# Gates' stage: two magnitude sums made in conditioning, Pool's shifts and the second rows' maxima regrouped, and more dummy products in attention's first pairs

## The edit

The load of the raw weights is reordered: wo and the first half of up come ahead of the three gate weights. ScalarE sums their magnitudes at the end of its sums in conditioning, and two of the four sums of the gates' stage are left. ScalarE scales and shifts wo and the whole of up (before: half of up), Pool only down (before: the other half of up and down). TensorE runs 20 dummy transposes before it turns chunk 0. For chunk 0, the weights' scales are made after the first of three maxima, not the second. For chunk 1, Pool weighs the rows for w = 2 without a wait for the signs, VectorE takes that maximum first and weighs w = 0 and 1 itself (before: Pool had w = 1). The later rows 2 and 3 are made and read between the two chunks, in banks 0 and 1, ahead of chunk 1's turns; 4 to 6 stay behind it. The last elementwise work on i and f waits for fewer reads in chunk 1. In attention, each unit ahead of the last pair has a dummy product of 512 columns, not each second one.

```diff
--- before.py
+++ after.py
@@ -97,6 +97,7 @@
 
 ARENA = 33600
 RAW_AT = ARENA - WL_COLS
+EARLY_PARTS = 2
 W0_GATES = ("wi", "wf", "wg")
 W0_REST = ("wo", "up", "down")
 W0_RAW = {"wo": 0, "up": KD * D, "wi": 9 * KD * D, "wf": 10 * KD * D, "wg": 11 * KD * D, "down": 3 * T * D}
@@ -201,13 +202,13 @@
         "ident_ready", "ones_ready", "row_step", "cols_ready", "c_quant", "c_turned")
     absum, scales_mm, scales, shifted, ternary, sides = S("absum", "scales_mm", "scales", "ada_shifted", "ternary", "sides")
     w_absum, w_sums_mm, w_shifted, x_var = S("w_absum", "w_sums_mm", "w_shifted", "x_var")
-    dve_absum, bias_in, shift_ready = S("dve_absum", "bias_in", "shift_ready")
+    dve_absum, bias_in, shift_ready, early_sums = S("dve_absum", "bias_in", "shift_ready", "early_sums")
     SMALL = ["wa0", "wa1", "wa2", "wa3"]
     piece = 2 * OUT6
     pieces = ADA["wa4"][1] // piece
     small_w_in = S(*(f"ada_in_{n}" for n in SMALL))
     wa4_in = S(*(f"wa4_in{j}" for j in range(pieces + 1)))
-    raw_in = dict(zip(W0, S(*(f"raw_in{i}" for i in range(len(W0))))))
+    raw_in = dict(zip([*W0, "up_rest"], S(*(f"raw_in{i}" for i in range(len(W0) + 1)))))
     dve_chain = m.dve_chain
     a = Arena(m.arena)
     n_small = ADA["wa4"][0]
@@ -319,15 +320,21 @@
                 sp.dma_start(big[i][:, 0:tail.start], io["ada_w"][:, at:at + tail.start]).then_inc(wa4_in[LAST].sem, 16)
                 sp.dma_start(big[i][:, tail], io["ada_w"][:, at + tail.start:at + piece]).then_inc(wa4_in[pieces].sem, 16)
             sp.wait_ge(*ternary.upto(len(SMALL)))
+
+            def raw_weight(name, lo, hi, done=None):
+                at = W0[name][0]
+                sp.dma_start(w_small[:, W0_RAW[name] + lo:W0_RAW[name] + hi],
+                             io["w0"][:, at + lo:at + hi]).then_inc(raw_in[done or name].sem, 16)
+
+            raw_weight("wo", 0, W0["wo"][1])
+            raw_weight("up", 0, W0["up"][1] // 2)
             for name in W0_GATES:
-                at, n = W0[name]
-                sp.dma_start(w_small[:, W0_RAW[name]:W0_RAW[name] + n], io["w0"][:, at:at + n]).then_inc(raw_in[name].sem, 16)
+                raw_weight(name, 0, W0[name][1])
             at, n = VECS["L0_ba4"]
             sp.dma_start(ba4, io["vecs"][at:at + n].partition_broadcast(P)).then_inc(bias_in.sem, 16)
             sp.dma_start(m.own_flags[:, :], io["own"]).then_inc(flags_in.sem, 16)
-            for name in W0_REST:
-                at, n = W0[name]
-                sp.dma_start(w_small[:, W0_RAW[name]:W0_RAW[name] + n], io["w0"][:, at:at + n]).then_inc(raw_in[name].sem, 16)
+            raw_weight("up", W0["up"][1] // 2, W0["up"][1], "up_rest")
+            raw_weight("down", 0, W0["down"][1])
             sp.wait_ge(*row_step.upto(STEPS["wa3", "squares"] + 1))
             load_weight_rows(sp, m, io, 0, rows_in)
             sp.wait_ge(*rows_in.upto(16))
@@ -429,6 +436,11 @@
             big_sum(4, wa4_in[4], 4, slice(0, piece))
             big_sum(5, wa4_in[LAST], LAST, slice(0, tail.start))
             big_sum(6, wa4_in[pieces], LAST, act_tail)
+            for n, (name, cols) in enumerate((("wo", W0["wo"][1]), ("up", W0["up"][1] // 2))):
+                act.wait_ge(*raw_in[name].upto(16))
+                nc.scalar.activation(spare[1][:, 0:cols], w_small[:, W0_RAW[name]:W0_RAW[name] + cols], ACT.Abs,
+                                     accum_out=m.rest_sums[:, n:n + 1]).then_inc(early_sums.sem, 1)
+                act.wait_ge(*early_sums.upto(n + 1))
             for i in range(LAST):
                 big_signs(i)
             for i, (raw, w) in enumerate(gate_w):
@@ -559,6 +571,7 @@
                 nc.vector.tensor_scalar(big[i], big[i], wscale[:, 4:5], MAGIC, ALU.mult, ALU.add).then_inc(shifted.sem, 1)
 
             def side(to, bound, compare):
+                dve.wait_ge(*early_sums.upto(EARLY_PARTS))
                 nc.vector.tensor_scalar(to, big[LAST], wscale[:, 4:5], bound, ALU.mult, compare).then_inc(sides.sem, 1)
 
             def before_product(tag):
@@ -742,8 +755,8 @@
 
     def __init__(self, nc, m, S, a, junk):
         self.nc, self.m, self.junk = nc, m, junk
-        self.small, self.scale = a.f32(8), a.f32(4)
-        self.raw_in = dict(zip(W0, S(*(f"raw_in{i}" for i in range(len(W0))))))
+        self.small, self.scale = m.rest_sums, a.f32(4)
+        self.raw_in = dict(zip([*W0, "up_rest"], S(*(f"raw_in{i}" for i in range(len(W0) + 1)))))
         self.absum, self.sums_mm, self.scales, self.shifted, self.ternary = S(
             "w_absum", "w_sums_mm", "w_scales", "w_shifted", "rest_ternary")
         self.shifted_far, = S("w_shifted_far")
@@ -755,15 +768,15 @@
         return self.m.arena[:, at:at + n]
 
     def magnitudes(self, act):
-        for n, (i, at) in enumerate(self.parts):
-            act.wait_ge(*self.raw_in[W0_REST[i]].upto(16))
-            act.wait_ge(*self.absum.upto(n))
+        for n, (i, at) in list(enumerate(self.parts))[EARLY_PARTS:]:
+            act.wait_ge(*self.raw_in[W0_REST[i] if at == 0 else "up_rest"].upto(16))
+            act.wait_ge(*self.absum.upto(n - EARLY_PARTS))
             w = self.raw(W0_REST[i])
             w = w[:, at:min(at + self.SUM_COLS, w.shape[1])]
             self.nc.scalar.activation(self.junk[:, 0:w.shape[1]], w, ACT.Abs, accum_out=self.small[:, n:n + 1]).then_inc(self.absum.sem, 1)
 
     def sums(self, pe, bank):
-        pe.wait_ge(*self.absum.upto(len(self.parts)))
+        pe.wait_ge(*self.absum.upto(len(self.parts) - EARLY_PARTS))
         for n, (i, at) in enumerate(self.parts):
             mm = self.nc.tensor.matmul(self.m.ps[:, bank + i:bank + i + 1], self.m.ones[:, :], self.small[:, n:n + 1],
                                        start=(at == 0), stop=(n + 1 == len(self.parts) or self.parts[n + 1][1] == 0))
@@ -780,8 +793,8 @@
         dve.wait_ge(*self.scales.upto(1))
         ch.mark(self.nc.vector.tensor_scalar(mean[:, 3:6], mean[:, 3:6], 1.0 / 127, None, ALU.mult))
 
-    NEAR = [("wo", 0, 1), ("up", 0, 2)]
-    FAR = [("up", 1, 2), ("down", 0, 1)]
+    NEAR = [("wo", 0, 1), ("up", 0, 1)]
+    FAR = [("down", 0, 1)]
 
     def piece(self, name, part, of):
         n = W0[name][1] // of
@@ -810,7 +823,7 @@
                                   bias=self.m.unshift[:, :]).then_inc(self.ternary.sem, 1)
 
     def close(self, S):
-        S.close(w_absum=len(self.parts), w_sums_mm=1, w_scales=1, w_shifted=len(self.NEAR), w_shifted_far=len(self.FAR))
+        S.close(w_absum=len(self.parts) - EARLY_PARTS, w_sums_mm=1, w_scales=1, w_shifted=len(self.NEAR), w_shifted_far=len(self.FAR))
 
 
 class LaterParams:
@@ -1028,13 +1041,15 @@
 
 
 
-    BESIDE = 2
+    BESIDE, BEFORE = 2, 4
     REST_SUMS = 5 * BANK
     FILLS = [("rows", n) for n in range(6)] + [("row", j) for j in range(BESIDE)]
-    FILLS += [("rows", n) for n in range(6, 12)] + [("row", j) for j in range(BESIDE, 7)]
+    FILLS += [("rows", n) for n in range(6, 12)] + [("row", j) for j in range(BEFORE, 7)]
     slot_of = {x: n for n, x in enumerate(FILLS)}
 
     def fill_bank(x):
+        if x[0] == "row" and BESIDE <= x[1] < BEFORE:
+            return (x[1] - BESIDE) * BANK
         return (6 + slot_of[x] % 2) * BANK
 
     def wait_free(eng, x):
@@ -1043,6 +1058,13 @@
         if n >= 0:
             what, j = FILLS[n]
             eng.wait_ge(*{"rows": ints_ready, "row": later.read}[what].upto(j + 1))
+
+    ORDER = [(0, 1, 2), (2, 0, 1)]
+    POOLED = [(1, 2), (2,)]
+    assert CH == len(ORDER)
+
+    def pooled_before(c):
+        return len([w for n in range(c) for w in POOLED[n]])
 
     def rows_of(c):
         return u_of[:, 1 - c % 2]
@@ -1085,19 +1107,18 @@
                 nc.vector.scalar_tensor_tensor(ve[:, p, :], rec[:, p, 0, :], 1e-8, mv[:, p, :, 1], ALU.add,
                                                ALU.add).then_inc(var_ready.sem, 1)
 
-                if c == 1:
-                    dve.wait_ge(*rest.ternary.upto(4))
                 if c >= 2:
                     dve.wait_ge(*turned.upto(6 * (c - 1)))
-                link(nc.vector.tensor_tensor(u[:, 0, :, :], mx[:, p, :, :], over_tiles(norm[0]), ALU.mult))
-                for w in range(3):
-                    if w == 2 and c == 0:
+                for w in ORDER[c]:
+                    if w in POOLED[c]:
+                        dve.wait_ge(*weighted.upto(pooled_before(c) + POOLED[c].index(w) + 1))
+                    else:
+                        if c == 1:
+                            dve.wait_ge(*rest.ternary.upto(3))
+                        link(nc.vector.tensor_tensor(u[:, w, :, :], mx[:, p, :, :], over_tiles(norm[w]), ALU.mult))
+                    mark(nc.vector.tensor_reduce(am[:, p, w, :], u[:, w, :, :], AX.X, ALU.max, apply_absolute_value=True))
+                    if w == 0 and c == 0:
                         rest.weight_scales(dve, REST_SUMS)
-                    if w == 2 and c:
```

(31 more changed lines are left out.)

## The program it belongs to

```python
def _weight_quant(w):
    scale = 1.0 / jnp.clip(jnp.mean(jnp.abs(w)), 1e-05)
    return jnp.clip(jnp.round(w * scale), -1, 1) / scale

def _bitlinear(x, w, nw, b=None):
    xn = x * jax.lax.rsqrt(jnp.mean(jnp.square(x), axis=-1, keepdims=True) + 1e-08) * nw
    xq = _act_quant(xn)       # 127 / max|xn| of the row, rounded
    return xq @ _weight_quant(w).T

mx = _layernorm(x) * (1 + sc_msa[:, None, :]) + s_msa[:, None, :]
i = _bitlinear(mx, wi, ni)
f = jax.nn.sigmoid(_bitlinear(mx, wf, nf))
i = jax.nn.silu(i) * (1 - f)
o = _hgrn_scan(i, f)
g = _bitlinear(mx, wg, ng)
o = _rmsnorm(o, gn, 1e-05) * jax.nn.silu(g)
attn_out = _bitlinear(o, wo, no_)
```

## The kernel as it stood

| what | value |
|---|---|
| device time, median of 3 runs | 918.49 us (917.56 to 920.27) |
| the profiled execution, its own time | 916.91 us |
| its span, slowest core (core 7) | 915.3 us, mean granted clock 0.869 |
| cores 0, 2, 4 | 914.3, 912.5, 912.6 us; clock 0.899, 0.877, 0.878 |
| cores 1, 3, 5, 6 | 906.4, 907.3, 906.3, 906.6 us; clock 0.904, 0.904, 0.902, 0.906 |
| busy, core 7 | TensorE 680.5, VectorE 663.5, ScalarE 537.3, Pool 258.0 us |

### Its profile

The page is one execution under the profiler, slowest core; times in us unless marked ns, Lnnn a source line. Parts: engine busy times, 40 slices in busy tenths (PEclk is TensorE's granted clock), DMA queues, the critical chain, the costliest instruction groups (busy, mean ns, idle before and its releaser), DMA issues. The chain is left out here.

```text
span 915.3 us, 16896 instructions; the slowest of 8 cores (906.3 to 915.3 us)
## 1 busy us (share of the span) xinstructions
PE 680.5 (74%) x5297; PEld 348.4 (38%) x5297; DVE 663.5 (72%) x1374; ACT 537.3 (59%) x686; POOL 258.0 (28%) x247
## 2 busy tenths in 40 slices
PE   1224674244779999999975896899999998565885
PEld 0112333122536433333333384643333334344474
DVE  3568867777675899999617567599999962887632
ACT  4867862136833388777871633347777787254422
POOL 1122326436644004000002744300440000354443
PEclk9657796557978899999996997999999999788898
DMA  8994000031033101000002102410100000211000
GB/s 250 338 325 145 40 1 1 0 102 48 1 105 110 36 2 36 2 2 1 2 2 83 66 2 97 123 42 2 37 2 2 1 2 2 81 70 42 0 1 12
DMA packets 18469, 50.78 MB, mean 55 GB/s; under 512 B 3904, under 2 KB 10957, under 8 KB 15950
## 3 DMA queue, kind: packets, MB, share of 16 engines
q1 hardware_dynamic: 18376, 49.70, 16.9%
q10 hardware_dynamic: 8, 0.00, 0.0%
HBM read 45.16 MB, written 4.47 MB: 54 GB/s over the span
## 5 line engine op out<-in xcount | busy, mean ns | idle before, releaser
L2889 ACT ACTIVATE arena<-ps 128x1024 f32<-128x1024 f32 x256 | 247.9, 1023 | 75.2 <-PE ps L2743 74.6
L2837 DVE TENSOR_REDUCE arena<-ps 128x1 f32<-128x512 f32 x448 | 276.0, 683 | 12.2 <-PE ps L2713 10.3
L2759 PE MATMUL ps<-arena 128*32 128x256 f32 x2048 | 158.6, 390 | 3.5 <-issue 1.3
L2713 PE MATMUL ps<-arena 48*128 48x512 bf16 x480 | 153.2, 386 | 2.4 <-DVE arena L2834 2.2
L2743 PE MATMUL ps<-arena 49*128 49x512 bf16 x512 | 114.5, 381 | 4.7 <-ACT arena L2889 4.3
L2713 PEld LDWEIGHTS ps<-arena 48*128 48x128 bf16 x480 | 41.6, 94 | 122.2 <-issue 118.3
L2042 POOL TENSOR_TENSOR arena<-arena,neghalf 128x4 f32<-128x4 f32 (+1 forms) x12 | 16.9, 1407 | 238.9 <-DVE arena L2008 130.5
L162 ACT ACT_TABLE_LOAD x15 | 19.2, 1283 | 97.2 <-PEq L2975 21.4
L2176 PE MATMUL ps<-arena,w 128*128 128x512 bf16 (+1 forms) x244 | 61.4, 417 | 14.0 <-DVE arena L2168 13.3
L2759 PEld LDWEIGHTS ps<-arena 128*32 128x32 f32 x2048 | 43.4, 108 | 69.6 <-issue 64.3
L2675 POOL COPY arena<-arena 128x64 f32<-128x64 f32 x64 | 11.6, 237 | 164.4 <-PE ps L2759 164.2
(11 more groups left out here) (391 smaller groups left out, 1222.0 us busy)
## 6 DMA issues: line engine op xcount, KB each, us to landing
arena<-in_ada_w SPq DMA_DIRECT2D x6, 1536.0 KB, 22.3
arena<-in_w SPq DMA_DIRECT2D x7, 1024.0 KB, 10.9
arena<-qk SPq DMA_DIRECT2D x72, 64.0 KB, 2.2
qk<-arena SPq DMA_DIRECT2D x16, 256.0 KB, 2.4
arena<-in_cond_w SPq DMA_DIRECT2D x1, 3584.0 KB, 14.1
arena<-in_w SPq DMA_DIRECT2D x3, 768.0 KB, 6.9
arena<-in_w SPq DMA_DIRECT2D x1, 2048.0 KB, 22.8
arena<-in_ada_w SPq DMA_DIRECT2D x1, 1792.0 KB, 10.5
```

The source lines that it names most:

```text
L2713: return nc.tensor.matmul(m.ps[:, bank:bank + BANK], q_st[rows, s, j // 2, q * P:(q + 1) * P], k_st[rows, s, j // 2, half * BANK:(half + 1 ...
L2759: mm = nc.tensor.matmul(m.ps[32 * j:32 * j + 32, PV_BANK + cols.start:PV_BANK + cols.stop], v_st[:, h // 2 % 2, t, j, :], prob[:, step % S ...
L2837: nc.vector.tensor_reduce(maxes[:, h % 2, col, half:half + 1], m.ps[:, bank:bank + BANK], AX.X, ALU.max).then_inc(maxed.sem, 1)
L2889: nc.scalar.activation(prob[:, step % SLOTS, 2 * r:2 * r + 2, :].rearrange("p j n -> p (j n)"), m.ps[:, (2 + 2 * r) * BANK:(4 + 2 * r) * B ...
```

## Measured

New time over old: 0.9933, so faster.

| | before | after |
|---|---|---|
| device time, median | 917.56 us (7 runs) | 914.08 us (7 runs) |
| ratio, 95% interval | | 0.9933 (0.9903 to 0.9962) |
| profiled execution | 916.91 us | 914.83 us |
| spans of the cores | 906.3 to 915.3 us | 900.4 to 913.3 us |
| core 7: span, mean granted clock | 915.3 us, 0.869 | 913.3 us, 0.870 |

The ratio leaves out runs in which one die ran at a lower clock throughout; one of the seven after (956.44 us) is such a run. By the ratio the kernel is 6.1 us faster (3.5 to 8.9 us); the two medians lie 3.5 us apart.

The account below looks back on a forecast made before the run. The prediction took the gates' path to run through ScalarE first, and the slow cores' clock to matter in attention's pairs. Sum: 918.5 - 2.7 (gates' stage) - 1.5 (half a chance of the clock held) = 914.3 us, range 908.5 to 919.5.

Parts of the forecast that it names:

- The dummies hold TensorE's clock: Attention's first pairs: doubled dummies bring slow cores 3 to 4 us nearer the others; half a chance, counted as -1.5 us.
- 2.5 us was feared: First pairs of both layers: at the lower clock the doubled dummies add up to 2.5 us; slower overall had chance 0.13.
- Early sums hidden in conditioning: Conditioning: two sums, some 2.9 us, leave the gates' stage for ScalarE's idle 5.95 us before 62.85 us, costing nothing.
- ScalarE gives most of it back with up's second half: Gates' stage: shifting and signing all of up adds about 1.9 us; ScalarE's signs end near 99.3 us, as before.
- Chunk 1's integers start as before, near 119 us: Gates' stage: rows 2 and 3, 2 x 2.9 us of TensorE, take up VectorE's lead; start near 119 us (before 118.93).
- The gain comes at the end of the stage: Gates' end: three rows behind the gates, not five; last product near 133.5 us, not 136.38; stage about -2.7 us.
- Pool's shorter shift frees VectorE: Gates' stage: with Pool's shift shorter, VectorE's maxima of chunk 1 end about 3 us earlier.

## Review

### Why the prediction came out right in its sum, and where its steps were off

The prediction was 914.3 us, from 2.7 us less in the gates' stage and 1.5 us less in attention's pairs, 4.2 us in all. The median was 914.08 us, with a ratio of 0.9933 (0.9903 to 0.9962) to the kernel before, that is 6.1 us less (3.5 to 8.9 us). That 914.3 and 914.08 lie so close is partly luck: the sum started at 918.5 us, and over more runs the kernel before took 917.56 us.

**The main cause.** Two parts of the change make the kernel faster, each measured by itself. With the doubled dummies alone it took 0.9949 of the time before (0.9922 to 0.9977): they keep TensorE's clock from falling in the first pairs, where it fell to 0.50 in 14 of 48 stretches without them and in none of 80 with them. With everything but them it took 0.9957 (0.9928 to 0.9986): the gates' stage is 4.0 us shorter, of which 2.6 us are left at the first pairs. Together they give 0.9933, a smaller gain than the product of the two (0.9906), with intervals that allow either. The two differ in kind. Averaged over the runs, the dummies took 1.1 us from the mean of the eight cores' spans and 4.8 us from the slowest, the other edits 3.8 us from the mean and 3.7 us from the slowest. Which of them is the larger in the kernel's time is not settled.

**The dummies hold TensorE's clock: right, but under-sized.** The prediction gave them half a chance of 3 to 4 us and counted 1.5 us. With a dummy for each second unit, the clock fell to 0.50 in 14 of 48 stretches (8 cores, two layers, three kernels: 2 of 16 before the change, 6 of 16 with the new gates' stage, 6 of 16 with the early sums alone), and the stretch from the first pair to the first turn took 15.8 to 16.6 us, not 12.7 to 13.2 us. With a dummy for each unit none of 80 stretches fell (at most 13.1 us), and VectorE stayed busy 4.00 of 4 us, so the dummies were free. Since eight cores count by the slowest and any of them may fall, the chance that matters is that of the worst core, not of one. Alone the dummies measured 4.7 us (2.1 to 7.2 us). What twice the dummies cost at the lower clock (2.5 us was feared) no run shows, since none of the 80 stretches had it.

The page "TensorEngine Tiling (Array Packing)" of the Trainium skill, section "Key Properties", says that tiles of TensorE work on their own, in parallel. That fits the trace: in the pairs at the full clock 7 products of 48 rows and 512 columns, on two groups of rows, fit into 1.22 us (core 7 of the changed kernel, from 290.05 us), while single products there start 0.22 us apart where they follow each other on the same rows.

**Early sums hidden in conditioning: right.** The prediction said that the sums of wo and half of up fall into ScalarE's 5.95 us of idle time. They did: the second waited 1.97 us for its load, 1.36 us of idle time were left, and the signs behind started at 62.88 us, not 62.85 us.

**ScalarE gives most of it back with up's second half: right.** Its shifts took 4.33 us in place of 2.62 us (1.9 us more was said), and the signs ended at 98.8 us (99.4 us before).

**Chunk 1's integers start as before, near 119 us: only where the clock held.** On core 7 they started at 120.93 us, since chunk 0's gate products ahead of them took 4.91 us, not 2.78 us. On core 4, where these took 2.78 us, they started at 117.2 us. Counted from the first work on x that is 40.0 us on core 7 and 37.2 us on core 4; before the change it was 38.0 us on core 7.

**The gain comes at the end of the stage: the right number with a step missing, and wrong as the reason for the kernel's time.** The prediction gave the 2.7 us to two rows of products moved from behind the gates to between the chunks. By its own count two such rows take 5.8 us of TensorE (2 x 2.9 us); it took off 2.9 us and named nothing that stops the rest. The trace names it: the last product waited 2.44 us (0.55 us before) for ScalarE, which read chunk 1's gates until 133.0 us. Chunk 1's gate products started 1.0 us late and the part behind them was 3.7 us shorter; that the last product started at 133.71 us (133.5 us was said) is the sum of two terms that the prediction had otherwise. With the two rows put back the stage's median rose from 53.4 to 56.1 us, so they are worth 2.7 us of it. But the kernel was then no slower: 0.9892 (0.9855 to 0.9928). The stretch that follows was 2 us shorter, since six of eight cores, not two, went through it without one more fall of TensorE's clock. In the four profiled kernels with the rows between the chunks 29 of 32 cores had the lower clock there and took 147.7 us or more for the stretch, in the four with the rows behind the gates 11 of 32; all others took at most 146.3 us. Why the place of the rows does this is open. From the first work on x to the pairs it took 202.1 us with the rows put back, 201.7 us as changed, 204.3 us before.

**What carries the gates' part is the early sums together with the rest of the regrouping.** With all four sums back in the gates' stage the way from the first work on x to the pairs was 204.3 us, the whole gain gone. With the early sums alone, in the old order of VectorE, it was 203.4 us, and the stage gained 1.0 us only (57.4 to 56.4 us). VectorE made the scales behind two maxima, 9.7 us after its first work on x (10.8 us before). Made after the first maximum, in the changed kernel, they came after 8.6 us. That this order is what lets the 2.9 us less of sums count is read from these times; no run changed the order alone.

**Pool's shorter shift frees VectorE: right, but a small part of the 3 us.** VectorE and Pool of core 7, before and then after:

```profile
92.44 3.92 POOL L800 TENSOR_SCALAR arena<-arena 128x2048 f32<-128x2048 f32 x2 [0.90 <-DVE arena L779]
...
94.54 1.86 DVE L1105 TENSOR_SCALAR arena<-arena 128x12 f32<-128x12 f32 x1
```

```profile
89.22 2.35 POOL L1156 TENSOR_TENSOR arena<-arena,srow 128x1024 f32<-128x1024 f32 x1
...
90.25 1.34 DVE L794 TENSOR_SCALAR wmean<-wmean 128x3 f32<-128x3 f32 x1
...
91.56 1.97 POOL L813 TENSOR_SCALAR arena<-arena 128x2048 f32<-128x2048 f32 x1
...
94.29 0.17 DVE L1126 TENSOR_SCALAR arena<-arena 128x12 f32<-128x12 f32 x1
```

An operation on 12 columns took 1.86 us before, ending when Pool's 3.92 us of shifts did; it took 0.17 us after, at 94.3 us, when Pool's shift had been over since 93.5 us. The section "SBUF: two separate sides" of the page "SBUF — State Buffer" of the Trainium skill says that VectorE and Pool share a pair of ports that one of them holds for a whole instruction. The trace agrees: 1.86 against 0.17 us for the same work. But the scales, made earlier, ran into the same thing: one of their operations took 1.34 us (0.17 us before) and ended with Pool's weighing at 91.6 us. So 0.5 us is the net gain here. Chunk 1's maxima ended 3.4 us earlier (111.0 us, before 114.5 us), as was said, and most of that comes from elsewhere: the earlier scales, and waits for the signs and for Pool (0.63 and 0.98 us before) that are gone.

**The 20 dummy transposes: not priced at all.** They bought nothing and may have cost 1.1 us of the stage: 53.4 us with them, 52.3 us without. TensorE ran them from 88.6 us, idled 4.5 us until chunk 0's rows were quantized, and chunk 0's gate products ran mostly at clock 0.50 on three of eight cores (4.9 to 5.2 us against 2.78 us), and at 0.81 on one (3.31 us). Before the change none did, and without the transposes two of eight did, so the new order of the stage has a part in it by itself. Over all profiled kernels with the new order it was 17 of 32 cores with the transposes and 2 of 8 without, a difference that chance can make. On the four cores with 2.78 us the stage took 51.8 to 52.4 us, no less than the 52.2 to 52.5 us of such cores without the transposes.

**Not seen: the clock gives a part back.** Of 4.0 us won in the stage 1.7 us were lost by the first pairs, by the extra fall told above. The two slowest cores also took 5 us more from layer 2's last exponential to the end (151 to 152 us against 146.4 us), at clock 0.50 from 790 to 810 us. Whether that comes from the change or by chance is open: with the transposes removed no core took more than 147.1 us there, with the sums put back one of eight took 150.3 us, and with the early sums alone two took 148.7 and 148.8 us.

### What to carry to other kernels

Dummy products that fill TensorE while VectorE sets the pace can be free, and on eight cores they are worth the fall of the worst core, not the average one: compare the mean of the cores' spans with the slowest to see which of the two an edit moves. A burst of dummies with 4.5 us of idle time behind it bought nothing here. Moving work out of a stage pays only if the engine that uses the result is free to take it. When a wait on one engine is shortened, look for the engine that ends the stage next. And a gain in one stage is to be followed through the next ones before it is believed.

### What the runs showed of the hardware

- The granted clock has a third value here beside 0.50 and 1.00: cores 2 and 3 of the changed kernel ran at 0.81 in the gates' stage, core 3 from 110 to 135 us in one piece:

```profile
110.00:135.00 25.00, 23.32 (x81) 7.55 (x80) 13.54 (x30) 16.91 (x37) 5.07 (x2) 0.81 0.01 1
```

  The page "TensorE: Matmul & The Clock Gate" of the Trainium skill, section "Seeing it yourself", tells of a limiter that takes a die to 13/16 of the clock (81%) when three of its cores run dense products. The value agrees; that dense products were the cause is not shown here.
- The same code on eight cores of one execution differs by 6.3 us in one stage of 53 us (51.8 to 58.1 us), in step with the clock: 51.8 to 52.4 us on the four cores whose 24 gate products took 2.78 us at 1.00, 54.5 us on the two where they took 4.9 us mostly at 0.50, and 56.0 and 58.1 us on cores 2 and 3, which were at 0.81 for 25 us of it.
